# Attention scores from two-part float32r rows in two halves of the array, with k on 128 partitions

### Which function is being tuned?

```python
x = L0_attn_hidden_states                      # (16, 512, 128) float32
xn = _layernorm(x, axis=-1)
# attention, 16 heads of 8, 4 key heads
q = (xn @ Wq.T + bq).reshape(b, t, H, HD)
k = (xn @ Wk.T + bk).reshape(b, t, HKV, HD)
v = (xn @ Wv.T + bv).reshape(b, t, HKV, HD)
q = q * cos + rotate_half(q) * sin
k = k * cos + rotate_half(k) * sin
k = jnp.repeat(k, G, axis=2); v = jnp.repeat(v, G, axis=2)
scores = jnp.einsum('bthd,bshd->btsh', q, k) * scale
probs = jax.nn.softmax(scores, axis=2)
context = jnp.einsum('btsh,bshd->bthd', probs, v).reshape(b, t, DIM)
attn = context @ Wo.T + bo
# feed-forward, each operand quantised to FP4 in blocks of 16 and back
gate = fp4_linear(xn, w_gate)                  # 128 -> 352
y = fp4_linear(xn, w_up)
ffn = fp4_linear(jax.nn.silu(gate) * y, w_down)
return x + attn + ffn
```

### What does the change do?

The scores contract over 33 rows instead of 72, and scoresT over 35 instead of 75. Each float32 value is cut into two parts: the high part keeps the top 20 bits (a mask on VectorE), the low part is the rest (one subtraction on GpSimd). The four products of parts make 32 rows of 8; one row of zeros and two rows for the maximum follow. Heads 0 and 1 of each group of four lie in partitions 0 to 34, heads 2 and 3 in partitions 64 to 98, so that matmuls of the two halves use different rows of the array; the data are float32, read by TensorE as float32r. k is computed by eight products in column tiles of 32, so that it lies on 128 partitions x 128 columns, and its rotated part needs no copy between partitions. The constant rows are set by memsets at the start, for which SyncE, TensorE and VectorE wait.

```diff
-NPROD = 9
-KC = NPROD * HD
-KM = KC + 3
+PARTS = 2
+PROD = PARTS * PARTS * HD
+MAXROW = PROD + 1
+KC = PROD + 1
+KM = MAXROW + PARTS
+LANES = (0, 64)
+TURN = (0, 2, 1, 3)
+TOP12 = 0xFFFFF000
...
-        qp = sb("qp", [P, 3, S], BF16)
-        kk = sb("kk", [64, S])
-        ksin = sb("ksin", [32, S])
-        kres = sb("kres", [32, S])
-        kp = sb("kp", [32, 3, S], BF16)
+        qp = sb("qp", [P, PARTS, S])
+        kk = sb("kk", [P, 2, P])
+        kres = sb("kres", [P, P])
+        kp = sb("kp", [P, PARTS, P])
         vstage = sb("vstage", [P, TT, 32])
 
-        Q = sb("Q", [KM, 2, H, S], BF16)
-        K = sb("K", [KM, 2, KV, S], BF16)
+        Q = sb("Q", [P, 2, H // 2, S])
+        K = sb("K", [P, 2, KV, S])
+        Qr, Kr = Q[:, :, :, :].bitcast(F32R), K[:, :, :, :].bitcast(F32R)
         V = sb("V", [P, 2, TT, KV, 32])
         negm = sb("negm", [P, KV, GH * TT])
-        mres = sb("mres", [P, GH * TT])
-        mp = sb("mp", [P, 8, GH * TT], BF16)
-        mrow = sb("mrow", [3 * GH * TT, P], BF16)
-        identb = sb("identb", [P, P], BF16)
+        mp = sb("mp", [P, 2, 2, PARTS, 2 * TT])
+        mrow = sb("mrow", [PARTS * GH * TT, P])
...
-            held(sp, s_ones, 6)
+            held(sp, s_ones, 11)
 
             def load_max(b, par, g):
 
                 held(sp, taken["mT"], b * KV + g + 1)
-                sp.dma_start(Q[KC:KM, par, GH * g:GH * g + GH, :], mrow[:, :]).then_inc(s_m[g], 16)
+                for p, lane in enumerate(LANES):
+                    sp.dma_start(Q[lane + MAXROW:lane + KM, par, 2 * g:2 * g + 2, :],
+                                 mrow[16 * p:16 * p + 16, :]).then_inc(s_m[g], 16)
 
             def load_k(b, par, half):
 
-                for j in range(3):
-                    sp.dma_start(K[24 * j:24 * j + 24, par, 2 * half:2 * half + 2, :],
-                                 repeated(k_scr, j * 32 * S + 2 * half * S, HD, KV * S, 2 * S)
-                                 ).then_inc(s_k[half], 16)
+                rows = [[0, PARTS], [KV * S, HD], [1, 2 * S]]
+                for a in range(PARTS):
+                    for lane in LANES:
+                        r = lane + PARTS * HD * a
+                        sp.dma_start(K[r:r + PARTS * HD, par, 2 * half:2 * half + 2, :],
+                                     bass.AP(tensor=k_scr.tensor, offset=(32 * a + 2 * half) * S, ap=rows)
+                                     ).then_inc(s_k[half], 16)
 
             def store_q(b, j):
-                held(sp, s_qp, 3 * b + j + 1)
+                held(sp, s_qp if j else s_qhi, b + 1)
                 sp.dma_start(q_scr[:, j, :, :], qp[:, j, :]).then_inc(s_qw, 16)
 
             def load_q(b, par, g):
                 if g == 0:
-                    held(sp, s_qw, 3 * 16 * (b + 1))
+                    held(sp, s_qw, PARTS * 16 * (b + 1))
                 gate(sp, s_scT, TILES * (b - 2) + 16 * (g + 1) if past(b) else 0)
 
-                sp.dma_start(Q[0:KC, par, GH * g:GH * g + GH, :],
-                             repeated(q_scr, g * 3 * 32 * S, 24, GH * S, GH * S)).then_inc(s_q[g], 16)
+                rows = [[0, PARTS], [GH * S, PARTS * HD], [1, 2 * S]]
+                for p, lane in enumerate(LANES):
+                    sp.dma_start(Q[lane:lane + PROD, par, 2 * g:2 * g + 2, :],
+                                 bass.AP(tensor=q_scr.tensor, offset=g * PARTS * 32 * S + 2 * p * S,
+                                         ap=rows)).then_inc(s_q[g], 16)
 
...
-                    held(sp, taken["k"], i + 3)
-                    gate(sp, s_kadd, i + 2)
-                    sp.dma_start(ksin[:, :], kk[32:64, :]).then_inc(s_kk, 16)
                     store_q(i + 2, 1)
-                    store_q(i + 2, 2)
                     load_q(i + 2, par, 0)
                     load_q(i + 2, par, 1)
                 if "C" in st:
                     gather_sums(sp, i, 0)
                 if "A" in st:
-                    held(sp, s_kp, 3 * (i + 3))
+                    held(sp, s_kp, i + 3)
                     for half in range(2):
-                        gate(sp, s_k[half], 3 * 16 * (i + 2))
-                    sp.dma_start(k_scr.rearrange("b r t -> r b t"), kp[:, :, :]).then_inc(s_kw, 16)
+                        gate(sp, s_k[half], 4 * 16 * (i + 2))
+                    for a in range(PARTS):
+                        sp.dma_start(bass.AP(tensor=k_scr.tensor, offset=a * 32 * S,
+                                             ap=[[P, TT], [S, 32], [1, P]]),
+                                     kp[:, a, :]).then_inc(s_kw, 16)
...
-            pe.wait_ge(s_ones, 8)
+            pe.wait_ge(s_ones, 11)
 
...
-                    pe.wait_ge(s_mp, 3 * (KV * b + k + 1))
-                    return nc.tensor.transpose(misc_b[:, 0:P],
-                                               mp[:, :, :].rearrange("p a n -> p (a n)"), identb[:, :])
+                    pe.wait_ge(s_mp, KV * b + k + 1)
+                    return nc.tensor.transpose(misc[0:PARTS * GH * TT, 0:P],
+                                               mp[:, k % 2, :, :, :].rearrange("p l a n -> p (l a n)"),
+                                               ident[:, :])
...
-                    return nc.tensor.matmul(bank(kind, b)[0:64, :], wkk[:, :], xnT[:, :], start=True, stop=True)
+                    for a in range(2):
+                        for t in range(TT):
+                            last = nc.tensor.matmul(bank(kind, b)[32 * t:32 * t + 32, a * P:a * P + P],
+                                                    wkk[:, a, :], xnT[:, t * P:t * P + P],
+                                                    start=True, stop=True, tile_position=(0, 32 * t))
+                    return last
...
-                h, t = q // TT, q % TT
+                g, slot, t, p = q // 16, q // 8 % 2, q // 2 % TT, q % 2
+                lane = LANES[p]
                 if q % 16 == 0:
-                    pe.wait_ge(s_q[h // GH], 16 * (b + 1))
+                    pe.wait_ge(s_q[g], 2 * 16 * (b + 1))
                     if q % 32 == 0:
-                        pe.wait_ge(s_k[h // GH // 2], 3 * 16 * (b + 1))
+                        pe.wait_ge(s_k[g // 2], 4 * 16 * (b + 1))
                 gate(pe, s_max, 32 * b + (q - NS) // 2 + 1)
-                nc.tensor.matmul(sc[:, q % NS, :], Q[0:KC, par, h, t * P:t * P + P],
-                                 K[0:KC, par, h // GH, :], start=True, stop=True).then_inc(s_sc, 1)
+                nc.tensor.matmul(sc[:, q % NS, :], Qr[lane:lane + KC, par, 2 * g + slot, t * P:t * P + P],
+                                 Kr[lane:lane + KC, par, g, :], start=True, stop=True).then_inc(s_sc, 1)
 
             def scoresT(b, par, e):
 
-                g, c, j = e // 16, e // GH % TT, e % GH
+                g, c, j = e // 16, e // GH % TT, TURN[e % GH]
+                lane, slot = LANES[j // 2], j % 2
                 if e % 16 == 0:
-                    pe.wait_ge(s_m[g], 16 * (b + 1))
+                    pe.wait_ge(s_m[g], 2 * 16 * (b + 1))
                 if last_batch(b) and e < NS:
                     pe.wait_ge(s_max, 32 * NB)
                 else:
                     ring = NS if last_batch(b) else 2
                     gate(pe, s_exp, TILES * b + e - ring + 1)
-                nc.tensor.matmul(transposed(b, e), K[0:KM, par, g, c * P:c * P + P],
-                                 Q[0:KM, par, GH * g + j, :], start=True, stop=True).then_inc(s_scT, 1)
+                nc.tensor.matmul(transposed(b, e), Kr[lane:lane + KM, par, g, c * P:c * P + P],
+                                 Qr[lane:lane + KM, par, 2 * g + slot, :], start=True,
+                                 stop=True).then_inc(s_scT, 1)
 
...
-                for j in range(GH):
+                for n, j in enumerate(TURN):
                     last = nc.tensor.matmul(cps[32 * j:32 * j + 32, :], V[:, par, c, g, :],
-                                            probs[:, (4 * m + j) % NP, :],
+                                            probs[:, (4 * m + n) % NP, :],
                                             start=m % 8 == 0, stop=m % 8 == 7,
                                             tile_position=(0, 32 * j))
...
-            dve.wait_ge(s_ones, 6)
+            dve.wait_ge(s_ones, 11)
 
...
-                h, t = q // TT, q % TT
-                g = h // GH
-                if q % 16 == 0:
-                    gate(dve, s_mp, 3 * (KV * (b - 1) + g + 1))
+                g, col = n // 8, n % 8
+                if n % 8 == 0:
+                    gate(dve, s_mp, KV * (b - 1) + g + 1)
                 dve.wait_ge(s_sc, TILES * b + q + 2)
-                col = (h % GH) * TT + t
-                nc.vector.tensor_reduce(negm[:, g, col:col + 2], sc[:, q % NS:q % NS + 2, :], AX.X,
+                nc.vector.tensor_reduce(negm[:, g, :].rearrange("p (l c) -> p l c", l=2)[:, :, col],
+                                        sc[:, q % NS:q % NS + 2, :], AX.X,
                                         ALU.max, negate=True).then_inc(s_max, 1)
+
```

(169 more changed lines are left out.)

### What does the profiler show before the change?

One profiled execution on the slowest core, in us unless ns is written; L12 is line 12 of the kernel. 1 busy time (PEld: TensorE's weight loads), 2 busy tenths in 40 slices (PEclk: granted clock), 3 DMA queues, 4 the chain that ended last, 5 costly groups with the idle time before them and its releaser, 6 DMA issues.

```text
span 1110.8 us, 22029 instructions
## 1 busy us (share of the span) xinstructions
PE 1025.9 (92%) x5161; PEld 364.9 (33%) x5161; DVE 873.1 (79%) x1193; ACT 704.5 (63%) x1384; POOL 680.6 (61%) x928
## 2 busy tenths in 40 slices
PE   2389999999999989999899999999899999999996
PEld 1023333333333333333233333333233333333332
DVE  6697998887979869797688978798697978988530
ACT  0006676766767656676666757676576767677693
POOL 5453758576575827757385775848467585846272
PEclk8568999999999989999899999999899999999998
DMA  6110111111011110101111010111101111110000
GB/s 228 57 43 34 43 46 38 50 30 64 19 56 41 43 47 26 58 28 51 44 32 63 24 58 30 46 51 37 52 21 52 39 47 52 39 48 12 12 13 31
DMA packets 33100, 50.12 MB, mean 45 GB/s; under 512 B 10624, under 2 KB 19072, under 8 KB 32960
## 3 DMA queue, kind: packets, MB, share of 16 engines
q1 hardware_dynamic: 32960, 48.61, 13.3%
HBM read 33.66 MB, written 12.58 MB: 42 GB/s over the span
## 4 chain that ended last, share of the span: by engine, by line
PE 57%; POOL 14%; DVE 12%; issue 11%; DMA 2%; POOLq 2%; ACT 2%; SPq 1%; DVEq 1%; ACTq 0%
PE cps L553 15%; PE scT L541 14%; PE sc L528 13%; DVE negm L751 6%; PE misc L518 4%; PE misc L493 4%; POOL qs L902 3%; DVE gt L778 2%; PE misc L501 2%; POOL qp L897 2%; POOL qs L914 2%; POOL xn L931 2%; POOL xn L933 2%; POOLq L303 1%; PE misc L507 1%
## 5 line engine op out<-in xcount | busy, mean ns | idle before, releaser
L751 DVE TENSOR_REDUCE negm<-sc 128x2 f32<-128x1024 f32 x512 | 607.1, 1211 | 125.7 <-PE sc L528 123.5
L654 ACT ACTIVATE probs<-scT 128x512 f32<-128x512 f32 x960 | 521.1, 594 | 241.1 <-PE scT L541 219.8
L528 PE MATMUL sc<-K,Q 72*128 72x512 bf16 x1024 | 357.6, 393 | 33.4 <-DMA K<-k_scr 24.3
L541 PE MATMUL scT<-Q,K 75*128 75x512 bf16 x960 | 370.1, 388 | 14.5 <-issue 12.2
L553 PE MATMUL cps<-probs,V 128*32 128x512 f32 x2048 | 276.4, 612 | 0.5 <-ACT probs L654 0.5
L541 PEld LDWEIGHTS scT<-Q,K 75*128 75x128 bf16 x960 | 94.5, 98 | 269.2 <-ACT probs L654 180.9
L528 PEld LDWEIGHTS sc<-K,Q 72*128 72x128 bf16 x1024 | 99.1, 99 | 153.1 <-DVE negm L751 52.2
L927 POOL TENSOR_TENSOR xn<-xn,xst 128x512 f32<-128x512 f32 x16 | 16.9, 1058 | 125.9 <-DVE xst L825 125.9
L931 POOL TENSOR_TENSOR hh<-hh,hmag 128x704 f32<-128x704 f32 x32 | 54.1, 1692 | 55.6 <-DVE hmag L710 55.4
L553 PEld LDWEIGHTS cps<-probs,V 128*32 128x32 f32 x2048 | 40.5, 108 | 107.0 <-ACT probs L654 93.5
L942 POOL TENSOR_TENSOR hh<-gt,up 128x352 f32<-128x352 f32 x64 | 59.5, 929 | 25.8 <-ACT up L635 23.8
(11 more groups left out here) (113 smaller groups left out, 1123.1 us busy)
## 6 DMA issues: line engine op xcount, KB each, us to landing
Q<-q_scr SPq DMA_DIRECT2D x64, 288.0 KB
q_scr<-qp SPq DMA_DIRECT2D x48, 128.0 KB
K<-k_scr SPq DMA_DIRECT2D x96, 48.0 KB
x_all<-x SPq DMA_DIRECT2D x16, 256.0 KB, 5.2
rep<-d_scr SPq DMA_DIRECT2D x16, 256.0 KB, 3.3
out<-ob SPq DMA_DIRECT2D x16, 256.0 KB, 2.1
k_scr<-kp SPq DMA_DIRECT2D x16, 96.0 KB, 1.8
ksin<-kk SPq DMA_DIRECT2D x16, 64.0 KB, 2.9
```

The costliest lines, as they stand in the source:

```text
L528: nc.tensor.matmul(sc[:, q % NS, :], Q[0:KC, par, h, t * P:t * P + P], K[0:KC, par, h // GH, :], start=True, stop=True).then_inc(s_sc, 1)
L541: nc.tensor.matmul(transposed(b, e), K[0:KM, par, g, c * P:c * P + P], Q[0:KM, par, GH * g + j, :], start=True, stop=True).then_inc(s_scT, 1)
L654: nc.scalar.activation(probs[:, e % NP, :], transposed(b, e), ACT.Exp, scale=SCALE).then_inc(s_exp, 1)
L751: nc.vector.tensor_reduce(negm[:, g, col:col + 2], sc[:, q % NS:q % NS + 2, :], AX.X, ALU.max, negate=True).then_inc(s_max, 1)
```

### How fast was the old version?

| | before |
|---|---|
| timed runs, us | 1124.06, 1116.2, 1120.65 |
| profiled execution, span, us | 1110.8 |
| PE (TensorE) busy | 1025.9 us, 92% |
| DVE (VectorE) busy | 873.1 us, 79% |
| ACT (ScalarE) busy | 704.5 us, 63% |
| POOL (GpSimd) busy | 680.6 us, 61% |
| chain that ended last | PE 57%, POOL 14%, DVE 12%, issue 11% |

### What was predicted before the run?

A balance of TensorE and ScalarE was taken as the bound. From 1120.65 us, -30 (splits), -6 (k product), +20 (tiling) and +16 (start) gave 1121 us, 8 times in 10 between 1068 and 1185.

### Did it help?

Run time went up by 28.6%.

The changed kernel took 1437.27 us (median; 1430.04 to 1450.3) against 1120.16 us: 1.286 times as long, 95% interval 1.2805 to 1.2917, 317 us more. It is slower by far, outside the predicted range.

The account below looks back on a forecast made before the run.

Parts of the forecast that it names:

- The step that failed: Path from GpSimd's splits to TensorE's wait: shorter splits were credited -30 us, with nothing counted for transfers between.
- cheaper scores are worth nothing: Score matmuls in each step: overlapping two half-array rows saves TensorE time that waiting for ScalarE puts back; counted as nothing.
- the cost of a step: Scores against small products on TensorE: about 290 new tiling changes at 0.07 us each, +20 us.
- Mis-sized: the start: Before the first scores: constant-row memsets take 28 us for 3.5, less about 8 from the shorter split; +16 us.
- 8 us back: Before the first scores at 41.80 us: the shorter split was to return about 8 us.
- the wait for GpSimd's splitting: Transpose of the maxima waiting for GpSimd: shorter splits save about 2 us in each of 15 batches, -30 us.
- The k product: The k product on TensorE, a 0.86 us float32 stream, takes about half in four column tiles: -6 us.
- The rival named as strongest: float32r scores stream in 0.43 us, steps grow about 0.33 us, 256 times, to about 1205 us; slower overall 0.39.

### Why was the prediction wrong?

**Main cause.** The kernel took 1437 us instead of 1120 chiefly because the q and k parts, which pass through DRAM to be spread over the rows, now set the length of a batch. They leave later and are loaded over two DMA engines of sixteen (busy share 0.13, 53 GB/s), in one serial path that crosses the batch boundary. With only the loads cut so that their outermost dimension is 16 or 8 in place of 2, the kernel took 1254 us: 183 of the 317 us. The Trainium skill, page "DMA: Bandwidth & Descriptors", section "Why a DMA increments its semaphore by 16 and not by 1", says that a DMA runs on the largest number of engines up to 16 that divides the outermost dimension of both sides. The traces agree for few engines: share 0.13 for an outermost 2, 0.19 (three engines, 78 GB/s) in the kernel before for an outermost 3. For 16 the share rose to 0.41; sixteen busy engines were not seen. The 183 us are the price of two engines against many. What two cost against the three of the kernel before was not run.

**The step that failed: the sum had no term for transfers.** It went from GpSimd's splitting straight to TensorE's wait and took what lies between, store, load and the queue that all loads share, as free. In the kernel before this was nearly true: with its transfers cut to almost nothing in 12 batches it took 1112 us instead of 1121. After the change the loads of Q move 128 KB in each of 8 a batch where 4 moved 288 KB, over two engines for three; for K, 8 of 64 KB where 6 moved 48 KB. That is 1536 KB a batch instead of 1440, but per engine 512 KB of Q instead of 384, and 256 KB of K instead of 96. The first store also leaves later, because VectorE takes the high parts at step 20: 24.5 us after the transpose of that batch's normalised input (654.56 to 679.07 us), where it was 13.6 (619.25 to 632.86). Small transfers then stand behind the loads: over the run VectorE stood 53 us for softmax sums, ScalarE 78 us for rows of maxima and TensorE 50 us for K (28 and 33 us of the last two at the start), and each of these engines holds up the others. Starting the same transfers 8 us earlier gave 1318 us, 119 us less, so lateness takes part too; wider loads with the late start gave more. The diff showed both, a leading dimension [0, 2] and the new place of the high parts.

**The clock fell as well.** Where TensorE stood waiting its granted clock fell: it had idled 3.28 us before the scoresT at 705.04 us, at a batch boundary, and from 700 to 720 us the mean was 0.66, a mix of its levels of 0.5 (1.2 GHz) and 1.0 (2.4 GHz), against 1.00 from 660 to 700. A context block in that stretch took 1.94 us instead of 1.07. It is 0.84 over the run, 0.96 before, and 0.92 with the loads spread. This follows the waits; it was not tried by itself.

**Right: cheaper scores are worth nothing.** The prediction held that scoresT waits for the exponentials through its two banks, so that overlapping scores buy no time. The two lanes do overlap (two matmuls in 0.50 us), and the third and fourth scoresT still wait for ScalarE. This is read from the trace; no run made the scores cheaper and left the rest.

**Mis-sized: the cost of a step.** Twenty us were set for changes of tiling (the array switching between tiles of different shape), 0.07 us each. With the loads spread, a step with one feed-forward product is 3.88 us against 3.47. Bf16 in the half tiles gives 3.69 us, float32r in the whole array 3.69 us; the whole kernels take 1185 and 1182 us against 1254. So half tiles cost some 0.2 us a step, and float32r another 0.2, for which the sum had nothing. Over 16 steps and 16 batches, 0.41 us is some 105 us. Each of the two runs gained 69 to 72 us, more than the 49 us that 0.19 us a step gives; the rest was not taken apart. The two runs also change how many rows are contracted or how elements are strided, so the split in halves is rough. The Trainium skill, page "TensorEngine Tiling (Array Packing)", section "Key Properties", says that changing the tiling mode drains TensorE. The 0.2 us a step of bf16 in half tiles would fit that, but no run isolates the drain itself.

**Mis-sized: the start.** Sixteen us were set; the first scores came at 72.0 us instead of 41.8, 30 us. The memsets were read rightly: VectorE's first normalisation moved from 8.83 to 30.34 us, 21.5 us. The rest was to be less than nothing (8 us back) and was 9 us more. That is the slow transfers: with the loads spread the first scores came at 61.2 us, 11 us earlier.

**Right, but half the size: the wait for GpSimd's splitting.** TensorE's wait for the split maxima disappeared, as forecast. The 30 us came from the idle time of the weight loads, 11.8 us in six batches; the matmuls themselves stood 6.3 us there. With the loads spread, the step that had held this wait took 3.90 us instead of 4.58 (medians), though other steps grew. In the changed kernel such a gain cannot show, since transfers set the path. The k product, set at half of 0.86 us, took 0.44 us in the chain.

**The rival named as strongest did not occur.** float32r was feared to stream 512 columns in 0.43 us. In the run over the whole array one score matmul follows another after 0.23 us (starts at 640.46 and 640.69 us).

The account: 183 us for loads over two engines instead of many, of which 18 at the start (first scoresT at 112.3 us instead of 130.2); 133 left, of which about 105 are the steps and 26 the later first scoresT (112.3 us against 86.5 before). From the traces: from the first context block to the last, the kernel with the loads spread took 115 us more than the kernel before (1114.8 against 999.9 us). What stays open is how the earlier high parts and the spread loads add up, since they were not run together, and what loads over three engines would have cost.

### What carries over to other kernels?

When a change rewrites an access pattern, read its outermost dimension before its bytes: a leading repeat of two with a step of zero put each load on two DMA engines, and loads without it made the kernel 183 us faster. Such a load need not show by itself: the kernel before, with a leading repeat of three and parts that left 11 us earlier in the batch, lost some 9 us to the transfers of 12 batches. Cost the whole path from the last arithmetic to the first use, with its stores, loads and what queues behind them, even where the profile before shows no wait on it. And before making an operation cheaper, look at what it waits for: here the wait was ScalarE's, so TensorE's saving bought nothing while its longer weight loads and the half tiles cost 0.41 us a step.

### What did the hardware show?

A GpSimd memset costs by its width per partition, not by partitions or type: 3.50 us for 4096 elements in 11 partitions of bf16 (the kernel before), in 3 of float32 and in 1 of float32, and 6.92 us for 8192 in one. In the changed kernel:

```profile
0.75 3.50 POOL L926 MEMSET K<- 3x4096 f32 x1 [0.29 <-POOLq L1143]
...
4.31 3.50 POOL L928 MEMSET K<- 1x4096 f32 x1
...
7.87 6.92 POOL L930 MEMSET Q<- 1x8192 f32 x1
```

So the constant rows of two lanes, a few partitions in all, took 28 us. float32r weight loads of 33 to 65 rows take 0.19 us, twice a bf16 load, while in the whole array its columns stream about as fast as bf16's (0.23 us for 512 against 0.22).
